# Attention row maxima: split into two bfloat16 parts before their transposition instead of after it

**Profiler page.** The page is one execution under the profiler, slowest core; times in us unless marked ns, Lnnn a source line. Parts: engine busy times, 40 slices in busy tenths (PEclk is TensorE's granted clock), DMA queues, the critical chain, the costliest instruction groups (busy, mean ns, idle before and its releaser), DMA issues.

```text
span 594.8 us, 13543 instructions
## 1 busy us (share of the span) xinstructions
PE 510.7 (86%) x4494; PEld 425.8 (72%) x4494; DVE 381.4 (64%) x667; ACT 339.0 (57%) x544; POOL 333.4 (56%) x463
## 2 busy tenths in 40 slices
PE   2993888999999999999999997883566789999996
PEld 2692677778777787777877776562466788888885
DVE  6485546667777878777887787563246545665653
ACT  1200233377676776667766774625726558788771
POOL 8020224277777877778777774524365464756760
PEclk9896989999999999999999998987779989999998
DMA  8400023378578676786766855604042334444421
GB/s 247 167 2 0 1 53 63 55 126 129 111 116 128 108 118 112 110 133 107 114 113 106 129 125 104 97 28 169 1 161 90 106 100 144 149 141 159 141 71 36
DMA packets 75347, 62.02 MB, mean 104 GB/s; under 512 B 7296, under 2 KB 70832, under 8 KB 75312
## 3 DMA queue, kind: packets, MB, share of 16 engines
q1 hardware_dynamic: 74464, 61.37, 48.1%
q10 hardware_dynamic: 848, 0.19, 0.2%
HBM read 23.52 MB, written 4.19 MB: 47 GB/s over the span
## 4 chain that ended last, share of the span: by engine, by line
PE 61%; ACT 15%; DVE 9%; issue 8%; POOL 3%; DVEq 2%; ACTq 1%; POOLq 0%
PE PO L1316 6%; PE PM L1201 4%; PE S L1293 4%; PE PM L1396 4%; PE S L1266 4%; PE PM L1203 4%; PE PM L1202 4%; ACT S L823 3%; PE S L1262 3%; PE PO L1228 2%; PE S L1277 2%; PE S L1247 2%; PE S L1282 2%; ACT hN L812 2%; PE S L1297 2%
## 5 line engine op out<-in xcount | busy, mean ns | idle before, releaser
L494 POOL TENSOR_SCALAR_AFFINE_SELECT PT<-PT 128x512 f32<-128x512 f32 x128 | 78.6, 638 | 69.1 <-ACT PT L766 69.1
L766 ACT ACTIVATE PT<-S 128x1536 f32<-128x1536 f32 x64 | 92.7, 1449 | 11.7 <-PE S L1297 10.9
L1064 DVE TENSOR_REDUCE mx<-S 128x4 f32<-128x1024 f32 x64 | 76.8, 1200 | 28.4 <-PE S L1266 28.4
L509 POOL TENSOR_TENSOR wL<-farena,wH 128x1024 fp32r<-128x1024 f32 x16 | 35.3, 2204 | 47.1 <-ACT wH L786 47.1
L1316 PE MATMUL PO<-PT,Va 128*32 128x256 f32 (+1 forms) x1024 | 55.8, 336 | 4.0 <-POOL PT L494 4.0
L452 POOL TENSOR_TENSOR QR<-QF,QB 128x512 f32<-128x512 f32 x32 | 37.1, 1158 | 38.9 <-ACT QB L723 38.6
L1040 DVE RECIPROCAL SC<-SC 128x256 f32<-128x256 f32 x32 | 55.6, 1738 | 0.9 <-DMA SC<-OS 0.8
L1128 DVE TENSOR_TENSOR gL<-S,gH 128x512 fp32r<-128x512 f32 x32 | 22.0, 691 | 52.0 <-ACT gH L827 52.0
L1293 PE MATMUL S<-QK 98*128 98x256 bf16 x256 | 39.6, 278 | 10.4 <-ACT PT L766 10.2
L823 ACT ACTIVATE S<-S,farena 128x256 f32<-128x256 f32 x64 | 25.8, 441 | 39.6 <-PE S L1203 39.6
L1067 DVE TENSOR_REDUCE mx<-S 128x4 f32<-128x512 f32 x64 | 43.5, 679 | 5.4 <-PE S L1282 5.4
(11 more groups left out here) (197 smaller groups left out, 1555.9 us busy)
## 6 DMA issues: line engine op xcount, KB each, us to landing
QK<-QB SPq DMA_DIRECT2D x192, 128.0 KB, 3.9
farena<-in_wx SPq DMA_DIRECT2D x16, 515.0 KB, 3.6
farena<-in_wx SPq DMA_DIRECT2D x16, 512.0 KB, 3.7
hN<-in_x SPq DMA_DIRECT2D x8, 512.0 KB, 9.5
AU<-OS SPq DMA_DIRECT2D x32, 128.0 KB, 3.9
SC<-OS SPq DMA_DIRECT2D x32, 128.0 KB, 3.6
out_h<-farena SPq DMA_DIRECT2D x16, 256.0 KB, 2.2
QK<-mB SPq DMA_DIRECT2D x64, 4.0 KB
```

The costliest lines, as they stand in the source:

```text
L494: pool.affine_select(out=v, in_=v, compare_op=ALU.is_ge, fill=0.0, base=0, pattern=[[0, GH], [1, P]], channel_multiplier=-1).then_inc(s_se ...
L766: nc.scalar.activation(PT[:, g, :], S2[:, :], ACT.Exp, scale=float(D) ** -0.5).then_inc(s_exp, 1)
L1064: dve.tensor_reduce(m[:, 1, :], S1[:, 0:1024].rearrange("p (h q) -> p h q", h=GH), AX, ALU.max).then_inc(s_mx, 1)
```

**Starting point.**

- median of 3 runs: 596.28 us (595.9 to 597.09)
- profiled execution: 596.58 us, span 594.8 us
- PE busy: 510.7 us (86%)
- DVE busy: 381.4 us (64%)
- ACT busy: 339.0 us (57%)
- POOL busy: 333.4 us (56%)
- chain that ended last: PE 61%, ACT 15%, DVE 9%, issue 8%

**Task.**

```
h = h + attn(layernorm(h), W1, b1, Wp, bp)

def attn(x, W1, b1, Wp, bp):            # S = 256, H = 16, d = 16
    h = x @ W1 + b1
    h = swapaxes(h.reshape(B, S, H, 3 * d), 1, 2)
    q, k, v = (h[..., :d], h[..., d:2*d], h[..., 2*d:])
    w = einsum('bhqd,bhkd->bhqk', q, k) / sqrt(d)
    mask = tril(ones((S, S)))
    w = softmax(w * mask - (1 - mask) * 1e6, axis=-1)
    a = einsum('bhqk,bhkd->bhqd', w, v)
    return swapaxes(a, 1, 2).reshape(B, S, E) @ Wp + bp
```

**Change tried.** The maxima are negated and split into two bfloat16 parts while they still have 128 queries on the partitions: `max_parts` writes them to the new buffer `mxp`, whose 16 columns for each half are part 0 of 8 heads, then part 1 of 8 heads. TensorE multiplies these 16 columns by a bfloat16 identity, so both parts are transposed by one product for each half; it waits on the new semaphore `s_mp`. `max_rows` is one copy of 16 rows of 256 to `mB`, and the two transfers read eight of its partitions each.

```diff
-        mB = sb("mB", [HU, 2, 2, S], BF16)
+        mB = sb("mB", [2 * HU, 2, S], BF16)
...
+        mxp = sb("mxp", [P, 2, TT, 2, HU], BF16)
...
+        s_mp = sem("s_mp")
...
                         sp.dma_start(QP[KQ + s:KQ + s + 1, (k + 1) % RING, :, :],
-                                     mB[:, (k + 1) % 2, s, :]).then_inc(s_mrow, 16)
+                                     mB[s * HU:(s + 1) * HU, (k + 1) % 2, :]).then_inc(s_mrow, 16)
...
                 if unit_ok(v):
                     row_max(v, k + 2, 1)
+                    max_parts(k % 2)
...
                 need(dve, s_mt, u + 2)
                 need(dve, s_mrow, u * 32)
-                dve.tensor_scalar(mB[:, b, 0, :], S1[0:HU, 1024:1024 + S], -1.0, None, ALU.mult)
+                dve.tensor_copy(mB[:, b, :], S1[0:2 * HU, 1024:1024 + S]).then_inc(s_ms, 1)
+
+            def max_parts(b):
+
+                m = mx[:, b, :].rearrange("p (t h) -> p t h", t=TT)
                 dve.drain()
-                dve.scalar_tensor_tensor(out=mB[:, b, 1, :], in0=S1[0:HU, 1024:1024 + S], scalar=-1.0,
-                                         in1=mB[:, b, 0, :], op0=ALU.mult, op1=ALU.subtract).then_inc(s_ms, 1)
+                dve.tensor_scalar(mxp[:, b, :, 0, :], m, -1.0, None, ALU.mult)
+                dve.drain()
+                dve.scalar_tensor_tensor(out=mxp[:, b, :, 1, :], in0=m, scalar=-1.0, in1=mxp[:, b, :, 0, :],
+                                         op0=ALU.mult, op1=ALU.subtract).then_inc(s_mp, 1)
...
-                    need(pe, s_mx, (u + 2) * 4)
+                    need(pe, s_mp, u + 2)
                     for tt in range(TT):
-                        ins = pe.transpose(S1[0:HU, 1024 + tt * P:1024 + (tt + 1) * P],
-                                           mx[:, (k + 1) % 2, tt * HU:(tt + 1) * HU], ident[:, :])
+                        ins = mm(S1[0:2 * HU, 1024 + tt * P:1024 + (tt + 1) * P],
+                                 mxp[:, (k + 1) % 2, tt, :, :].rearrange("p s h -> p (s h)"),
+                                 identb[:, :], start=True, stop=True, skip_group_check=True)
                     ins.then_inc(s_mt, 1)
```

**Estimate beforehand.** TensorE was taken to bound attention: 3.5 us saved over 32 units, less 0.5 us for the first and last, VectorE about even, so 596.3 - 3.0 = 593.3 us. It predicted 593.4 us, range 591.3 to 596.6.

**Outcome.** New time over old: 1.0155, so slower.

The changed kernel takes 605.73 us (median of 4 runs, 603.57 to 607.31) against 596.22 us (4 runs, 595.9 to 597.09): ratio 1.0155, 95% interval 1.0121 to 1.0188. It is slower by 9.5 us. The profiled execution has a span of 605.5 us at a mean granted TensorE clock of 0.949 (before: 594.8 us at 0.948).

A forecast was written before the change was run, and what follows sets the result against it.

The forecast's parts named there:

- TensorE bounds attention, so its time counts: Attention, 115 to 402 us: TensorE bounds the time, its traced waits coming to some 14 us of 287.
- Two bfloat16 transposes take 0.11 us instead of 0.22, 3.5 us saved: TensorE, transposes of the maxima: 0.11 us saved for each of 32 units, less 0.5 us for first and last units.
- The two small passes take 0.35 to 0.45 us and about cancel what is removed: VectorE: loses the second row pass, 0.41 us, gains two 128x16 passes of 0.35 to 0.45 us together; about even.
- The join has 0.61 us to spare, which takes the passes in: VectorE, the slot with the join: it had idled 0.61 us before the join, which takes in the two passes.
- The strongest way to slower: Passes of 0.3 us each delay join and TensorE: 8 us cost against 3.5 gained, 600 us; slower by over 0.2%: 0.10.
- Parts in time for the transposes; the transfers have room: Parts ready at about 309.1 us precede transposes beginning at 309.50; the row copy's two transfers have microseconds of room.

**Why the prediction was wrong.**

The prediction was 593.4 us, 2.8 us faster, with a range of 591.3 to 596.6. The kernel became 9.5 us slower (596.22 to 605.73 us, ratio 1.0155, interval 1.0121 to 1.0188).

**The main cause of the measured outcome.** The two small VectorE passes that make the bfloat16 parts stand ahead of the join, the addition of the projected attention to the image, and are held there by GpSimd. Alone they last 0.175 us each. In the changed kernel the first lasts 0.808 us in the median, and in the 26 slots from 125 to 365 us it ends 0.03 us after the GpSimd operation beside it; in the odd slots the second lasts 0.61 us beside GpSimd's bias addition and ends 0.03 us after its first half. The join, ahead of which VectorE had idled 0.61 us, now begins 1.5 us after the last maximum, TensorE waits 1.16 us for it in such a slot (12.0 us instead of 2.9 us in ten waits), and the odd slot's period grows from 9.59 to 10.63 us. Three runs show it from three sides. The passes alone, added to the kernel before, took 610.37 us, ratio 1.0253. The changed kernel with two GpSimd operations cut to 2 columns, which leaves out most of the third part of queries and keys and of a bias addition, took 593.12 us, and the kernel before with the same cut 595.07 us: no loss is left, and the passes last 0.176 us in the median. The changed kernel with the passes moved behind the join took 595.59 us, ratio 1.0006 (0.9982 to 1.0029), with the second pass still held for 0.61 us.

The Trainium skill, in "SBUF — State Buffer", section "Who interferes with whom", states a rule that fits: VectorE and GpSimd share a pair of SBUF ports as an exclusive lock, held for a whole instruction, which a copy or `tensor_scalar` in a two-port mode takes, and two SBUF inputs contend with GpSimd's reads; "Issue order, not op shape, decides who blocks." The trace agrees for both of its cases: the `tensor_scalar` ends 0.03 us after the GpSimd operation that began first, and the pass with two SBUF inputs lasts 0.61 us beside one and 0.18 us without. That a GpSimd operation holds the passes is shown; that the ports are the reason, no run shows. The row passes read PSUM: the two before the change had 0.40 and 0.41 us in the median, the one copy after it 0.40 us.

Point by point:

- *TensorE bounds attention, so its time counts.* Right for the odd slots: there 0.1 us more or less on TensorE moved the period by as much (9.48, 9.59 and 9.70 us with three forms of transposition). Not for the even slots, whose period was 8.75 us with all three: there the query and key products behind the transposes wait for the low part of their inputs, which VectorE makes (in one and the same slot 0.43, 0.32 and 0.22 us with the three forms), so what the transposes save is waited away. Only half of the 32 units could have gained.
- *Two bfloat16 transposes take 0.11 us instead of 0.22, 3.5 us saved.* This step failed. The pair is shorter (0.28 us for 0.38), but the stretch around it grew from 0.66 to 0.76 us. The bfloat16 products alone left the time at 595.36 us, ratio 0.9981 (0.9945 to 1.0018). The price had been taken from products with 128 weight columns; with 16 columns the weight load does not start ahead of its product. With 128 columns the stretch is 0.56 us and the predicted 0.11 us are there. The Trainium skill, in "TensorE: Matmul & The Clock Gate", section "Weight-path perf modes — Fast Weight Load (FWL) and DoubleRow", ties a faster load to 128 weight columns that are not float32. The trace agrees on the side of width (0.56 and 0.76 us), but the float32 loads of 8 columns also ran ahead, so the runs do not show that this mode is the reason.
- *The two small passes take 0.35 to 0.45 us and about cancel what is removed.* This step failed by most: with the gaps beside them they took 1.6 us in the odd slot (306.57 to 308.16 us) and the join began 0.9 us later than its slack allowed. The size came from two small operations of another kind, `BATCH_NORM_AGGREGATE`, which GpSimd does not hold: those of the row ran beside a GpSimd operation, and all 64 in the kernel before last 0.15 to 0.18 us. What GpSimd does where the passes were to go was not looked at. The trace before shows it: the last maximum ends at 308.66, and this operation of GpSimd runs until 308.99:

```profile
307.83 1.16 POOL L458 TENSOR_TENSOR QB<-QR,QB 128x512 bf16<-128x512 f32 x1
```

- *The join has 0.61 us to spare, which takes the passes in.* The slack was read rightly, and this was the path, but the passes used it up and more.
- *The strongest way to slower*, passes that outlast this slack and delay the join, is what happened, with 0.6 to 0.8 us for a pass instead of the supposed 0.3. Slower by over 0.2% had been given a chance of 1 in 10. Its sum did not hold together either: twice 0.3 us would still have fitted into 0.61 us, and 8 us lost against 3.5 gained make 600.8 us, not 600.
- *Parts in time for the transposes; the transfers have room.* Right: TensorE waited 0.8 us once for the parts in the whole of attention, and with the passes behind the join they were ready 0.36 us ahead.

**What to carry to other kernels.**

Before a VectorE pass over SBUF is put somewhere, look at what GpSimd does there: a pass of 0.18 us cost up to 0.88 us beside a GpSimd operation of 1.16 us, and what stands behind it in VectorE's order pays. Place such passes behind whatever another engine waits for: moving them behind the join took 605.7 us back to 595.6 us. And price a product with few weight columns from one with as few, by the distance of its neighbours and not by its own duration: 0.28 us for the pair stood for a stretch that had grown.

**What the runs showed of the hardware that was not expected.**

- A VectorE `tensor_scalar` from SBUF to SBUF over 16 values in each partition ended 0.03 us after a GpSimd operation that began earlier, in 26 slots of 26; with two SBUF inputs a pass of 0.176 us lasted 0.61 us and also ended 0.03 us after the GpSimd operation that began before it. `BATCH_NORM_AGGREGATE`, just as small, lasted 0.15 to 0.18 us with and without a GpSimd operation beside it.
- Two bfloat16 products with 16 weight columns and 128 moving columns, between products with 128 weight columns, made the stretch 0.20 us longer than the same products with 128 weight columns (0.76 and 0.56 us), although the narrow weight load itself was the shorter one (0.087 and 0.098 us). Float32 products with 8 weight columns stood between them, at 0.66 us, with loads that began ahead. What decides this, width or the change of width within one type, stays open.
